# A recommendation tower on one core: new engine order with two blocks in flight, samples on partitions in layer 2

**Trace summary.** How to read it: one execution, slowest core, us unless ns; L and a number is a source line. 1 busy time by engine, 2 the same in 40 slices (tenths; PEclk the granted TensorE clock), 3 DMA queues, 4 the chain that set the end, 5 groups by cost and what they waited for, 6 DMA issues and landing times.

```text
span 183.4 us, 4404 instructions
## 1 busy us (share of the span) xinstructions
PE 151.0 (82%) x1693; PEld 105.0 (57%) x1693; DVE 101.1 (55%) x249; ACT 98.5 (54%) x262; POOL 99.8 (54%) x114
## 2 busy tenths in 40 slices
PE   0499979862699497759999999999969997878773
PEld 0295754550467365347578875768847454763372
DVE  0727932487258565733496893859768348620210
ACT  3323365874337547722595877558576656452422
POOL 4777778778778778777778778778710000000000
PEclk9999999999589789966999999999999999999999
DMA  4954355433111111111111111111100000000000
GB/s 102 238 145 133 94 143 99 127 84 88 23 27 32 27 26 32 25 25 29 26 27 34 27 29 29 27 26 32 24 16 0 4 2 2 4 4 0 0 0 4
DMA packets 8775, 8.32 MB, mean 45 GB/s; under 512 B 3889, under 2 KB 5809, under 8 KB 8754
## 3 DMA queue, kind: packets, MB, share of 16 engines
q0 software_dynamic: 3328, 3.41, 10.5%
q1 hardware_dynamic: 5426, 4.62, 9.0%
HBM read 8.02 MB, written 0.00 MB: 44 GB/s over the span
## 4 chain that ended last, share of the span: by engine, by line
POOL 53%; issue 19%; PE 16%; ACT 4%; DVE 4%; DMA 3%; POOLq 1%; ACTq 0%; DVEq 0%
POOL emb L280 53%; PE bank L442 5%; PE bank L479 3%; PE bank L469 2%; PE bank L384 1%; PE bank L400 1%; DMA emb<-in_table,idx 1%; DMA ids_raw<-in_ids 1%; PE bank L488 1%; ACT sq L638 1%; PE bank L413 1%; ACT z_t L680 1%; DVE z_stats L912 1%; POOLq L93 1%; DVE var_p L876 1%
## 5 line engine op out<-in xcount | busy, mean ns | idle before, releaser
L280 POOL DMA_INDIRECT emb<-in_table,idx x104 | 98.6, 948 | 33.1 <-issue 31.4
L400 PE MATMUL bank<-spr,proj_w 128*128 128x512 f32 x64 | 36.8, 659 | 0.2 <-DVE terms L895 0.2
L876 DVE TENSOR_REDUCE var_p<-sq 128x16 f32<-128x512 f32 x32 | 21.7, 679 | 12.9 <-ACT sq L638 12.8
L638 ACT ACTIVATE sq<-bank 128x512 f32<-128x512 f32 x32 | 19.3, 602 | 11.9 <-PE bank L400 11.7
L605 ACT COPY spr<-bank 64x512 f32<-64x512 f32 x32 | 18.5, 579 | 7.3 <-PE bank L384 6.9
L358 PE MATMUL bank<-con,emb 128*128 128x128 f32 x52 | 10.0, 311 | 14.9 <-DMA emb<-in_table,idx 14.9
L895 DVE TENSOR_TENSOR terms<-bank,rstd_p 128x512 f32<-128x512 f32 x32 | 21.6, 681 | 0.4
L369 PEld LDWEIGHTS bank<-gram,emb_t 128*128 128x128 f32 x104 | 15.3, 207 | 11.3 <-issue 6.4
L358 PEld LDWEIGHTS bank<-con,emb 128*128 128x128 f32 x52 | 6.9, 157 | 24.3 <-DMA emb<-in_table,idx 21.1
L384 PE MATMUL bank<-spread,emb_n 128*128 128x192 f32 (+4 forms) x128 | 20.5, 303 | 0.1
L442 PE MATMUL bank<-wl,feats_t 128*128 128x512 f32 x40 | 19.1, 597 | 1.1 <-ACT feats_t L671 0.6
(11 more groups left out here) (101 smaller groups left out, 179.7 us busy)
## 6 DMA issues: line engine op xcount, KB each, us to landing
emb<-in_table,idx POOLq DMA_INDIRECT x104, 2.5
w<-in_w_t SPq DMA_DIRECT2D x5, 256.0 KB
wl<-in_wl_t SPq DMA_DIRECT2D x5, 256.0 KB
dense_sb<-in_dense SPq DMA_DIRECT2D x4, 128.0 KB
w<-in_w_t SPq DMA_DIRECT2D x4, 128.0 KB, 2.1
wsi_raw<-in_wsi_rep SPq DMA_DIRECT2D x1, 208.0 KB, 2.7
con<-in_consts SPq DMA_DIRECT2D x1, 205.5 KB
con<-in_consts SPq DMA_DIRECT2D x1, 128.0 KB, 2.4
```

The costliest lines, as they stand in the source:

```text
L280: pool.indirect_dma_start(emb[:, t, i, h * D:(h + 1) * D], None, table, bass.IndirectOffsetOnAxis(ap=idx[:, at:at + 1], axis=0),).then_inc ...
L400: pe.matmul(proj_ps[n % 3][:], proj_w[:, h, :], spr[:, g % 2, h, :], start=True, stop=True)\
L638: act.activation(sq[:, h * BS:(h + 1) * BS, :], proj_ps[n % 3][:].rearrange("e (b p) -> e b p", p=PROJ), ACT.Square).then_inc(s_sq, 1)
L876: dve.tensor_reduce(var_p[:, a], sq[:, a, :], AX.X, ALU.add).then_inc(s_var_p, 1)
```

**Starting point.**

| what | value |
|---|---|
| time, median of 3 (lowest to highest) | 185.12 us (185.12 to 185.38) |
| the profiled execution: its own time / its span | 185.24 us / 183.4 us |
| TensorE busy (matmuls) | 151.0 us, 82% |
| VectorE / ScalarE / GpSimd busy | 101.1 / 98.5 / 99.8 us |
| mean granted TensorE clock | 0.953 |
| TensorE busy by stretch 20 to 60, 60 to 100, 100 to 140 us | 31.27, 33.19, 38.58 of 40 us |
| GpSimd's share of the chain of waits | 53% (issue 19%, TensorE 16%) |

**Reference program.**

```python
e = stack([tbl_f[ids[:, f]] for f in range(26)], axis=1)     # 512 samples x 26 rows x 64, gathered
x = layer_norm(dense_t @ Wd.T, gd, bd)                       # 512 x 128
y = layer_norm(einsum('bnd,ed->bne', e, Ws), gs, bs)         # each gathered row to 128, normalised
y = einsum('bne,pn->bep', y, Wsi)                            # 26 rows to 32
y = layer_norm(y, gsi, bsi)
T = concatenate([x[:, None, :], swapaxes(y, 1, 2)], axis=1)  # 33 vectors of 128 per sample
Z = einsum('bnd,bmd->bnm', T, T)
z = layer_norm(Z[:, TRIL_I, TRIL_J] @ Wl.T, gl, bl)[:, :384] # 528 pairs -> 512, 384 of them used
h = concatenate([z, dense_t], axis=1)
h = maximum(h @ W_top1 + b_top1, 0)                          # 512
h = maximum(h @ W_top2 + b_top2, 0)                          # 256
y = h @ W_top3                                               # 1
```

**Patch.** A new order, other banks, and another form of layers 2 and 3.

- The order is by periods. In period p TensorE turns, multiplies by the gram matrix and spreads block p, and projects and pairs block p-1. VectorE and ScalarE follow the same split, so the whole chain from `turn` to `spread_rows` of a block lies within one period.
- The tile that ends with block p-2 begins its features at period p (`turn_feats` part 0), part 1 at the next, z and layer 1 at the next, layers 2 and 3 at the next.
- Two banks hold projections; features and layer 1 have a bank of their own (`hid_ps`).
- Layer 2 uses the hidden values as weights (samples on partitions), 4 products of 256 columns and one for the bias; layer 3 is one VectorE instruction with an accumulated output.
- Features are laid out in other chunks (3 taken whole, 2 packed); scaled weights go to a tensor of their own; each tile's 128 outputs are stored by a DMA of their own.

The core of the diff:

```diff
-        proj_ps = banks[3:6]
+        proj_ps = banks[3:5]
+        wide_ps, hid_ps, pair_ps = banks[5:8]
...
-        STEPS = range(-1, BLOCKS_ALL + 9)
+        PERIODS = range(BLOCKS_ALL + 5)
...
+            for t in range(TILES):
+                sp.wait_ge(s_y, t + 1)
+                sp.dma_start(out[:, t * P:(t + 1) * P].rearrange("o p -> p o"), y[:, t:t + 1]).then_inc(s_out, 16)
...
-                    for m in range(H2 // P):
-                        last = pe.matmul(wide_ps[:, m * P:(m + 1) * P], w2[:, k, m * P:(m + 1) * P], h1_t[:, k, :],
-                                         start=(k == 0 and m == 0), stop=(k == H1 // P - 1), skip_group_check=True)
+                    last = pe.matmul(wide_ps[:, 0:H2], h1_t[:, k, :], w2[:, k, :], start=False, stop=(k == H1 // P - 1))
...
+            for p in PERIODS:            # TensorE
+                for g in blocks(p):
+                    turn(g)
+                for g in blocks(p - 1):
+                    project(g, 0)
+                for g in blocks(p):
+                    gram_rows(g)
+                for t in tiles(p - 5):
+                    turn_feats(t, 0)
+                for t in tiles(p - 6):
+                    turn_feats(t, 1)
+                for t in tiles(p - 7):
                     turn_z(t)
+                for g in blocks(p - 1):
+                    project(g, 1)
...
+                for t in tiles(p - 5):
+                    wide(t, (0, 1))
+                for t in tiles(p - 6):
+                    wide(t, (3, 4))
+                    if t == TILES - 1:
+                        keep_clock()
+                for t in tiles(p - 7):
+                    layer1(t, (0, 1))
+                for t in tiles(p - 8):
+                    layer2_bias(t)
+                    layer2(t)
+                for g in blocks(p):
+                    spread_rows(g)
+                for t in tiles(p - 5):
+                    wide(t, (2,))
+                for t in tiles(p - 7):
+                    layer1(t, (2,))
+                for g in blocks(p - 1):
+                    pair(g)
...
+            for p in PERIODS:            # ScalarE
+                for g in blocks(p):
+                    copy_turned(g)
...
+                for t in tiles(p - 7):
+                    normalise_z(t)
+                for g in blocks(p - 1):
+                    squares(g, 0)
+                for t in tiles(p - 5):
+                    copy_feats(t, 0)
+                for t in tiles(p - 6):
+                    copy_feats(t, 1)
                 for t in tiles(p - 8):
                     relu1(t)
+                for t in tiles(p - 7):
+                    scale_z(t, 0)
+                for g in blocks(p - 1):
+                    squares(g, 1)
...
+                for g in blocks(p):
+                    row_std(g)
+                for t in tiles(p - 7):
+                    scale_z(t, 1)
+                for g in blocks(p - 1):
+                    proj_std(g)
+                for t in tiles(p - 7):
+                    scale_z(t, 2)
...
+                for t in tiles(p - 5):
                     pack_pairs(t)
...
+                for g in blocks(p):
+                    copy_spread(g)
+                for g in blocks(p - 1):
+                    copy_pairs(g)
+                for t in tiles(p - 6):
                     z_std(t)
...
+            def outputs(t):
...
+                dve.scalar_tensor_tensor(h2_w[:], wide_ps[:, 0:H2], 0.0, top[:, 1, :], ALU.max, ALU.mult,
+                                         accum_out=y[:, t:t + 1]).then_inc(s_y, 1)
+
+            for p in PERIODS:            # VectorE
+                for t in tiles(p - 7):
+                    z_scales(t)
+                for t in tiles(p - 5):
+                    turn_pairs(t, 0)
+                    turn_pairs(t, 1)
+                for g in blocks(p - 1):
+                    proj_variances(g, 0)
+                for g in blocks(p):
+                    row_products(g)
+                    row_variances(g)
+                for g in blocks(p - 1):
+                    proj_variances(g, 1)
+                for g in blocks(p):
+                    normalise_rows(g)
+                for g in blocks(p - 1):
+                    proj_rstd(g)
+                    normalise_proj(g, 0)
                     normalise_proj(g, 1)
...
+                for t in tiles(p - 6):
                     z_variances(t)
+                for t in tiles(p - 7):
+                    add_dense(t)
+                for t in tiles(p - 8):
+                    outputs(t)
```

More of the change, by code:

```diff
@@ L66, in pair_chunks, with rect @@
 def pair_chunks():
[L68 to L74, removed]
+    def rect(r0, r1, c0, c1):
+        return [(r, c) for r in range(r0, r1) for c in range(c0, c1)]
+    neighbours = [(y + 2, y + 1) for y in range(10, 32, 2)]
+    rest = rect(20, 24, 22, 30) + rect(20, 32, 30, 32) + rect(12, 16, 14, 18) + rect(24, 28, 26, 30)
+    for y in range(10, 30, 4):
+        rest += rect(y + 2, y + 4, y + 2, y + 4)
+    packed = [rect(12, 20, 18, 32) + neighbours, rest]
+    return [rect(0, 4, 0, 32), rect(4, 8, 0, 32), rect(8, 12, 0, 32)] + [x + [None] * (P - len(x)) for x in packed]
 def columns(widths):
@@ L320, in dense_layer1, with turn_x @@
                 pe.wait_ge(s_w1d, 16 * DK)
-                if m >= 2:
-                    pe.wait_ge(s_hd, m - 1)
+                if m:
+                    pe.wait_ge(s_hd, m)
                 for k in range(DK):
-                    last = pe.matmul(proj_ps[1 + m % 2][:], w1[:, ZK + k, m * P:(m + 1) * P], dense_t[:, :, k, :],
+                    last = pe.matmul(hid_ps[:], w1[:, ZK + k, m * P:(m + 1) * P], dense_t[:, :, k, :],
                                      start=(k == 0), stop=(k == DK - 1))
                 last.then_inc(s_hd_ps, 1)
-            reader = {"turn_ps": (s_gram, 2), "wide_ps": (s_xt, 1)}
+            def turn_x():
+                for t in range(TILES):
+                    pe.wait_ge(s_x_n, t + 1)
+                    last = pe.transpose(wide_ps[:, t * P:(t + 1) * P], x_n[:, t, :], ident)
+                last.then_inc(s_xt_ps, 1)
             def sum_x():
@@ L354, in turn @@
                 pe.wait_ge(s_rows[g], 16 * HALVES * len(new_gathers(j)))
-                pe.wait_ge(*reader["turn_ps"])
-                reader["turn_ps"] = (s_emb_t, g + 1)
+                if g:
+                    pe.wait_ge(s_emb_t, g)
+                if j == 0 and t >= 2:
+                    pe.wait_ge(s_z_t, ZK * (t - 1))
                 for n, i in enumerate(new_gathers(j)):
@@ L427, in turn_feats @@
-                for n, chunk in enumerate(parts[part]):
-                    last = pe.transpose(turn_ps[:, n * P:(n + 1) * P], chunk, ident)
-                last.then_inc(s_ft_ps, 1)
[L431 to L450, removed]
+                    pe.wait_ge(s_ft, 2 * t + 1)
@@ new lines, in turn_feats, with wide @@
+                    chunks = [packed[:, t, n, :] for n in range(2)]
+                for n, chunk in enumerate(chunks):
+                    last = pe.transpose(hid_ps[:, n * P:(n + 1) * P], chunk, ident)
+                last.then_inc(s_ft_ps, 1)
+            def wide(t, chunks):
+                for k in chunks:
+                    pe.wait_ge(s_ft, 2 * t + k // 3 + 1)
+                    if k == 0:
+                        if t == 0:
+                            pe.wait_ge(s_wl_g, CHUNKS)
+                            pe.wait_ge(s_wl_aux, len(SUM_CHUNKS))
+                        else:
+                            pe.wait_ge(s_y, t)
+                    last = pe.matmul(wide_ps[:], feats_t[:, k, :], wl_g[:, k, :], start=(k == 0), stop=(k == CHUNKS - 1))
+                    if k == CHUNKS - 1:
+                        last.then_inc(s_wide, 1)
@@ L452, in turn_z, with keep_clock @@
+            def keep_clock():
+                pe.wait_ge(s_prod, BLOCKS_ALL)
+                for _ in range(CLOCK_PRODUCTS):
+                    pe.matmul(gram_ps[:], ident, wl[:, 0, :], start=True, stop=True)
             def turn_z(t):
                 pe.wait_ge(s_z_n, t + 1)
-                pe.wait_ge(*reader["turn_ps"])
-                reader["turn_ps"] = (s_z_t, ZK * (t + 1))
+                pe.wait_ge(s_emb_t, min(BLOCKS * (t + 2), BLOCKS_ALL))
                 for k in range(ZK):
@@ L458, in turn_z, with layer1 @@
                 last.then_inc(s_zt_ps, 1)
-            def layer1(t):
-                if t == 0:
+            def layer1(t, part):
+                if t == 0 and 0 in part:
                     pe.wait_ge(s_w1z, 16 * ZK)
[L463 to L466, removed]
+                if 0 in part:
+                    pe.wait_ge(s_ft, 2 * (t + 1))
+                for k in part:
@@ L481, in layer2 @@
                 last.then_inc(s_h2_ps, 1)
[L483 to L500, removed]
-                    turn_z(t)
[L502 to L508, removed]
-                    spread_rows(g)
[L510 to L525, removed]
-                    pair(g)
```

(148 more changed lines are left out.)

270 lines of the change are left out of this document (114 added, 156 removed).

**After the run.** Run time went up by 0.91%.

The changed kernel takes 187.17 us (median of 16; 185.75 to 188.96) where the kernel before takes 185.31 us. The ratio is 1.0091, with a 95% interval of 1.0065 to 1.0116: 1.9 us slower. Its mean granted clock, 0.963, is the lowest of the 16 executions; the six with 0.978 to 0.981 took 185.75 to 187.32 us. So the account has more of the clock's cost in it than most executions. Medians are of all executions, while ratios leave out those over 1.5% above the fastest of the same kernel (two of the 16 here).

What follows compares the result with a forecast made beforehand. The prediction took gathers to bound the old kernel until the last block, and a loop through TensorE and VectorE to lengthen the new periods: 185.1 - 12.5 + 12 + 2 = 187 us, 8 times in 10 between 177 and 194 us.

Steps and rivals of the forecast that it cites:

- 12.5 us off: Tail after the last turn: 48 us would fall to about 35.5 us, so 12.5 us less.
- 12 us for the periods: Turns of the blocks: periods of 8.75 us on average would bring the last turn 12 us late, at 147.5 us.
- 2 us for the clock: Granted clock around 45 to 90 us: its dips, absorbed by slack before, would now add about 2 us.
- The gathers set the pace before: Old kernel's 16 turns: 7.9 us apart, all but the first ended by a gather's arrival; 48 us of tail follow.
- Block 15's chain: Last turn to end of pair products: about 16 us without steps for other blocks between, where before 25.4 us.
- about 19 us for features, normalisation, layers and the store: Tail after the last pair products: features, wide, normalisation, three layers and store take about 19 us, before 22.6 us.
- A loop in every period: Each period: turn to squares 2.1 us, VectorE's list 5.2, pair products 0.77; 8.1 us without tile work, 8.75 on average.
- TensorE cannot turn block p+1 before it has paired block p-1: TensorE's order in each period: the next turn waits for pair products, which wait for VectorE's whole list of 5.2 us.
- The clock dips between 45 and 90 us: Granted clock dips to 0.5 to 0.8 there; slack absorbed that before, now it would add about 2 us.
- The strongest way to the other side: Tile work fits TensorE's waits: periods near 8.2 us, last turn about 139.5 us, end near 177 us; faster given 0.37.

**Why the prediction was right on the time, and where its sum was wrong.**

The forecast was 187 us and slower; 187.17 us was measured, against 185.31 us before. The mechanism (a shorter tail, paid for by longer periods) is right, but the total is right partly by luck: its sum of 12.5 us off, 12 us for the periods and 2 us for the clock has two large terms that were both too large. Measured, the part behind the last turn became 3.7 us shorter (48.3 to 44.6 us), not 12.5 us, and the last turn came 6.9 us later, not 12 us.

The main cause of the measured outcome is that the stretch from the last turn to the last pair products gained 9.9 us and two things took more than that back. Turns 8.5 us apart in place of 7.9 us cost 8.5 us over 15 intervals, and a first turn 1.6 us earlier (14.6 and 16.2 us) gives some of it back: the last turn moved by 6.9 us, from 135.1 to 142.0 us. The new store of the outputs, 128 single elements from 128 partitions, ends 8.05 us after the outputs are ready, where the one row of before ends after 1.6 us: 6.45 us more (5.6 to 5.9 us in four other traces with this store). With the outputs laid on four rows before the store, and nothing else changed, the kernel took 180.84 us, 2.1% faster than the kernel before (1.55 to 2.65%). So without the new form of the store the change is a gain.

- *The gathers set the pace before: all turns but the first wait for one; 48 us of tail follow the last.* Right for the last turn, which sets the tail's start: it waited 1.40 us for its gather. Misread for the others: the 15 waits (36.0 us) are those of seven turns' matmuls (14.9 us) and of their weight loads again. From 90 to 129 us no turn waited more than 0.43 us; it seems that TensorE was catching up, busy 38.58 of 40 us from 100 us. Now its matmuls wait 1.9 us for gathers.
- *Block 15's chain now runs through in 16 us instead of 25.4 us.* Right: from the start of the last turn to the end of the last pair products 15.8 us were measured, against 25.7 us.
- *Then about 19 us for features, normalisation, layers and the store.* This is the step that failed. From the end of the pair products to the end of the span 28.8 us were measured. 6.45 us of the difference are the store: the prediction gave its new form no price. Another 2.65 us are the clock: six matmuls took 5.49 us with a granted clock of 0.50 (1.2 GHz) in most of them that take 2.84 us at 1.00 (2.4 GHz). Without these two, 19.7 us are left. With two unused products in TensorE's waits ahead of the six the clock stayed up in the trace and the kernel took 183.84 us, 3.3 us less.
- *A loop in every period, VectorE's whole list and the pair products in it, makes periods of 8.75 us, last turn at 147.5 us.* The loop is there: in one period of the trace the turn, the first projection and its squares take 2.25 us, VectorE's list 5.2 us and the pair products 0.8 us, 8.3 us with layer 2 of a tile fitted in beside them. The size was off: turns 8.5 us apart and the last at 142.0 us, so 5.5 us too much. 3.9 us of these are the periods, for which the prediction added too much tile work and setup; 1.6 us are the first turn, which it left at its old place.
- *TensorE cannot turn block p+1 before it has paired block p-1.* True of the order, but not the only limit. With the turn moved ahead of the pair products the kernel took 188.38 us and periods stayed at 8.6 us; with the copy of the pairs moved as well, 187.77 us and 8.5 us. Taking 0.8 us of VectorE's work out of each period, by summing 8 of 32 squares, did shorten periods, by 0.28 us, to 8.25 us (183.71 us). So several branches of nearly the same length close the loop: VectorE's list, and the projections with their squares close behind. TensorE's own work is close too: it is busy 7.9 us of the 8.6 us of a late period, as much as the gathers' pace. Which of them carries the rest of the 0.6 us is open; a shorter projection or shorter copies were not tried.
- *The clock dips between 45 and 90 us, absorbed before, would now cost 2 us.* Near in size, wrong in place: the six matmuls slowed by 2.65 us are the dip of the tail. In the new kernel the clock is 1.00 in every stretch from 40 to 152 us, where TensorE was busy 14.3 to 15.1 of every 16 us. Before, it dipped behind waits for gathers:

```profile
47.46 1.12 PE L358 MATMUL bank<-con,emb 128*128 128x128 f32 x4 [5.01 <-DMA emb<-in_table,idx]
...
48.00:52.00 4.00, 4.00 (x72) 2.56 (x71) 1.04 (x2) 1.63 (x4) 3.08 (x4) 0.51 0.17 28
```

The Trainium skill, "TensorE: Matmul & The Clock Gate", section "HAM oscillation — how this bites in real kernels", tells of a kernel in which TensorE's wait for a DMA brings the slow clock back in every step of its loop; the trace of the old kernel agrees (a wait of 5.01 us, then 0.51). The new dip came in the tail, behind three waits for VectorE and ScalarE of 1.40, 1.30 and 0.57 us, with TensorE busy 1.64 of 4 us (0.90, 0.50, 0.75 in the windows from 156 us). With two unused products in them it did not come (1.00 and 1.00); with the outputs laid on rows the same waits stood there and the clock was 1.00 too, so what decides in a given execution is open.
- *The strongest way to the other side: tile work fits, periods of 8.2 us, 177 us.* It happened in part: 8.5 us, and the last turn at 142.0 us, nearer to its 139.5 us than to the 147.5 us of the forecast. The 180.84 us with the outputs laid on rows are what the new order is worth with such periods and a plain store.

**What to carry to other kernels.**

When a change moves an output onto partitions, price the store again by its form, not its bytes: here 512 bytes as single elements ended 8.05 us after they were ready, one row of 2048 bytes 1.6 us after, and one product with the identity plus a copy (0.8 us up to the issue of the store) avoids it. When an order is made shallower to shorten a tail, compare its period with the pace of what feeds it, and with the work of the fullest engine: 0.6 us over the gathers in each of 15 periods, less an earlier start, took back 6.9 us of 9.9. In this loop through three engines, nearly balanced, neither new order tried freed anything, and taking work from one engine paid only up to the next branch. When the kernel's clock differs from execution to execution, compare executions of a like clock before adding up gains.

**What the runs showed of the hardware.**

The late end of the store is not the moving of data. The DMA view of the kernel after, from 176 to 187 us (40 slices of 0.27 us):

```profile
DMA  0000000000002000000000000000000000000000
...
DMA packets 144, 0.00 MB, mean 0 GB/s; under 512 B 144, under 2 KB 144, under 8 KB 144
...
out_y<-y SPq DMA_DIRECT2D x1, 0.5 KB
```

All 144 packets lie in one slice at about 179.4 us; the span ends at 186.6 us, 7 us later, with no packet in between. Meanwhile SyncE waits 7.3 us for this store, by the view of its waits. In the four other traces with this store the end came 7.2 to 7.5 us after the outputs (of the last tile's `y`), with four rows of 512 bytes 2.3 us after, product and copy included. The Trainium skill, "DMA: Bandwidth & Descriptors", section "Specifications", says that below 512 bytes the DMA engines do a read-modify-write. That fits the difference between rows of 512 bytes and single elements of 4; no run here shows that mechanism itself, and none varied the number or the size of the elements.

The stores of the earlier tiles seem to weigh on the gathers as well. The first of them is issued at 90.4 us. The windows from 88 to 104 us of the kernel after, and of the run with the outputs laid on rows:

```profile
88.00:104.00 16.00, 15.00 (x187) 9.14 (x186) 9.99 (x23) 8.98 (x25) 12.34 (x13) 1.00 0.40 29
```

```profile
88.00:104.00 16.00, 14.98 (x186) 9.18 (x185) 9.98 (x23) 9.16 (x26) 12.30 (x13) 1.00 0.14 28
```

The DMA engines are busy 0.40 of the time against 0.14 for the same 28 to 29 GB/s. In the same stretch the share is 0.29 to 0.36 in the four other traces with these stores, and 0.13 in the other one without them. Here this cost nothing that can be seen, since the turns hardly wait for gathers and the last turn stood at 141.8 us without those stores and at 142.0 us with them; in a kernel that the gathers bind it could.
